# Scores and long products of the last two layers as half-height row tiles, in pairs on two banks, with a schedule written out over the batches

## The edit

Scores now contract 48 rows (50 with the two rows of the maximum) instead of 96 (98), and sit in rows 0 to 63 or 64 to 127 of the array, by head. The probability score of a step and the shift score 26 steps ahead lie on opposite halves, and write to different banks. Each 128-row product of O, f, i, g and H becomes two 64-row products: for the first half of the list the upper rows go to bank 0 and the lower rows to bank 1, then the other way round. Gates keep both column chunks at once. The tables of steps are new: each job has a step and the number of batches by which it comes late (gates i and g two batches, f one to two, state update at steps 47 and 48 two batches late); normalized x has a buffer of its own, and x_parts has two. The loop over the batches is gone: all steps are written out, so waits are on constants. The last batch's f, i, g and H follow the general table, where before they had a table of their own.

```diff
-LEAD = 27
-SHARED = {2: "T3", 4: "A0", 7: "A1", 9: "M1", 21: "M2", 23: "X0", 26: "X1", 31: "T0", 39: "M3", 46: "T1", 54: "M4",
-          58: "T2"}
-PIECES = (("O0", (10, 11)), ("O1", (14, 15)), ("H0", (29, 31)), ("H1", (33, 35)), ("f0", (36, 38, 39, 41)),
-          ("i0", (42, 43, 46, 47)), ("g0", (49, 51, 54, 55)), ("f1", (56, 58, 59, 61)), ("i1", (62, 63, 1, 3)),
-          ("g1", (6, 9, 17, 21)))
+LEAD = 26
+STRIP = 64
+TERM_ROWS = 3 * DH
+ROWS = TERM_ROWS + 2
+SHARED = {2: ("T3", 1), 5: ("A1", 1), 7: ("M1", 0), 22: ("X0", 1), 23: ("M2", 0), 25: ("X1", 1), 30: ("T0", 0),
+          34: ("T1", 0), 39: ("M3", 0), 47: ("A0", 0), 50: ("T2", 0), 55: ("M4", 0)}
+PIECES = {"O": ((1, 9), (1, 10), (1, 11), (1, 13)),
+          "i": ((2, 17), (2, 18), (2, 19), (2, 21), (2, 26), (2, 27), (2, 29), (2, 31)),
+          "g": ((2, 35), (2, 37), (2, 38), (2, 41), (2, 42), (2, 43), (2, 45), (2, 46)),
+          "H": ((1, 49), (1, 51), (1, 53), (1, 54)),
+          "f": ((1, 57), (1, 58), (1, 59), (1, 61), (1, 62), (2, 1), (2, 3), (2, 6))}
+ADDED = 14
+STATS, AGGREGATE, RSTD_AT, NORM = (15, 16), 17, 18, (19, 20)
+UPDATE = (47, 48)
+CUT_ACT = CUT_POOL = 49
...
+    def head_of(turn):
+        return turn % 4
+    def strip(head, rows):
+        return slice(STRIP * (head // 2), STRIP * (head // 2) + rows), head % 2
...
-                    nc.tensor.matmul(s2[st % 2], k_st[g][0:ROWS, head, kc * P:(kc + 1) * P], q_st[g][0:ROWS, head, :],
+                    at, slot = strip(head, ROWS)
+                    nc.tensor.matmul(s2[st % 2], k_st[g][at, slot, kc * P:(kc + 1) * P], q_st[g][at, slot, :],
                                      start=True, stop=True).then_inc(s["s2_full"], 1)
...
-                    nc.tensor.matmul(s1[st % 2], q_st[g][0:FULL, head, tile * P:(tile + 1) * P], k_st[g][0:FULL, head, :],
+                    at, slot = strip(head, TERM_ROWS)
+                    nc.tensor.matmul(s1[st % 2], q_st[g][at, slot, tile * P:(tile + 1) * P], k_st[g][at, slot, :],
                                      start=True, stop=True).then_inc(s["s1_full"], 1)
...
+            def run_piece(job, batch, n):
+                pieces = len(PIECES[job])
...
+                lists = [gate_terms(job, batch, c) if job in "fig" else row_terms((job, batch), c) for c in range(KC)]
+                size = 2 * len(lists[0]) // pieces
+                second = n >= pieces // 2
...
+                from_ = size * (n - pieces // 2 * second)
+                for i in range(from_, from_ + size):
+                    for j in range(2):
+                        c = 1 - j if second else j
+                        rows = slice(STRIP * j, STRIP * (j + 1))
+                        stationary, moving, to = lists[c][i]
+                        last = nc.tensor.matmul(to, stationary[rows], moving[rows], start=(not second and i == 0),
+                                                stop=(second and i == len(lists[c]) - 1))
```

More of the change, by code:

```diff
@@ L1287, in shared_index @@
[L1287 to L1295, removed]
+LEAD = 26
+STRIP = 64
+TERM_ROWS = 3 * DH
+ROWS = TERM_ROWS + 2
+STACK_IN = 8 * 16
+SHARED = {2: ("T3", 1), 5: ("A1", 1), 7: ("M1", 0), 22: ("X0", 1), 23: ("M2", 0), 25: ("X1", 1), 30: ("T0", 0),
+          34: ("T1", 0), 39: ("M3", 0), 47: ("A0", 0), 50: ("T2", 0), 55: ("M4", 0)}
@@ new lines, with timeline, shared_job @@
+PIECES = {"O": ((1, 9), (1, 10), (1, 11), (1, 13)),
[4 rows of a table added]
+PIECE_AT = {st: (job, n, delta) for job, at in PIECES.items() for n, (delta, st) in enumerate(at)}
+ADDED = 14
+STATS, AGGREGATE, RSTD_AT, NORM = (15, 16), 17, 18, (19, 20)
+UPDATE = (47, 48)
+CUT_ACT = CUT_POOL = 49
+def timeline():
+    return [(st, b) for b in range(-1, B + 2) for st in range(STEPS) if b >= 0 or st >= STEPS - LEAD]
+def shared_job(st, b):
+    if st not in SHARED:
+        return None
+    job, delta = SHARED[st]
+    if job[0] == "M":
+        n = NG * b + int(job[1])
+        return (job, n) if 0 <= n < NG * B and b < B else None
+    return (job, b - delta) if 0 <= b - delta < B else None
@@ L1298, in heads, with long_piece @@
+def long_piece(st, b):
+    if st not in PIECE_AT:
+        return None
+    job, n, delta = PIECE_AT[st]
+    return (job, b - delta, n) if 0 <= b - delta < B else None
+SHARED_ORDER = [j for j in (shared_job(*t) for t in timeline()) if j]
+PARTED_ORDER = [j for j in SHARED_ORDER if j[0][0] in "MAX"]
+LONG_ORDER = [p[:2] for p in (long_piece(*t) for t in timeline()) if p and p[2] == 0]
 def heads(m, sb):
@@ L1301, in heads @@
     c_parts = m["c_parts"]
-    q_st = [sb(f"q_stack{g}", [P, GH, S], F32R) for g in range(NG)]
-    k_st = [sb(f"k_stack{g}", [P, GH, S], F32R) for g in range(NG)]
+    q_st = [sb(f"q_stack{g}", [P, GH // 2, S], F32R) for g in range(NG)]
+    k_st = [sb(f"k_stack{g}", [P, GH // 2, S], F32R) for g in range(NG)]
     prob = sb("prob", [P, 2, GH, S])
@@ L1307, in heads @@
     attn = sb("attn", [P, ST, D])
+    xn = sb("xn", [P, ST, D])
     inv = sb("inv", [P, ST, GH])
     attn_parts = sb("attn_parts", [P, 2, KC, S], F32R)
-    x_parts = sb("x_parts", [P, 2, KC, S], F32R)
+    x_parts = [sb(f"x_parts{n}", [P, 2, KC, S], F32R) for n in range(2)]
     minus_max = sb("minus_max", [P, 2, ST, GH])
@@ L1314, in heads @@
     c2 = sb("c2", [P, KC, S])
-    gate = {k: sb(f"gate_{k}", [P, S]) for k in "fig"}
+    gate = {k: sb(f"gate_{k}", [P, KC, S]) for k in "fig"}
     xwo = sb("xwo", [P, ST, D])
@@ L1365, in apart @@
[L1365 to L1397, removed]
+        return 0 <= b < B
@@ L1399, in heads, with apart, shared_bank, done @@
+    def apart(job):
+        return {"A1": 0, "X1": 1}.get(job[0]) if job[1] == B - 1 and job[0] != "M1" else None
+    def shared_bank(job):
+        return shared if apart(job) is None else s1[apart(job)]
+    def done(order, job):
+        return order.index(job) + 1
     with nc.Block() as block:
@@ L1456, in _ @@
                 load_values(0, g)
[L1457 to L1466, removed]
+            for n in range(NG * B):
+                shift(n)
+                if n + 3 < NG * B:
+                    load((n + 3) // NG, (n + 3) % NG)
+                    load_values((n + 3) // NG, (n + 3) % NG)
         @block.scalar
@@ new lines, in _ @@
+            nc.scalar.activation(c_parts[:, 0], c2[:, :, :], ACT.Identity).then_inc(s["state_hi"], 1)
+            for st, b in timeline():
+                if attends(b):
+                    n = STEPS * b + st
+                    kc, head = st % 16 // 4, head_of(st)
+                    act.wait_ge(s["s2_full"], n + 1)
+                    wait(act, s["burst_done"], n // 4 - 1)
+                    nc.scalar.activation(prob[:, kc % 2, head, :], s2[st % 2], ACT.Exp, scale=0.25).then_inc(s["exp_done"], 1)
+                group = NG * b + st // 16
+                if st % 16 == 1 and 1 <= group <= NG * B:
@@ L1531, in _ @@
-            walk(step, act.Fori)
+                        to = attn_parts if job[0][0] == "A" else x_parts[job[1] % 2]
+                        nc.scalar.activation(to[:, 0, c, :], shared_bank(job)[:, :], ACT.Identity).then_inc(s["shared_hi"], 1)
+                piece = long_piece(st, b)
+                if piece and piece[0] != "O" and piece[2] == len(PIECES[piece[0]]) - 1:
+                    job, batch, _ = piece
+                    at = done(LONG_ORDER, (job, batch))
+                    if job == "f":
+                        act.wait_ge(s["state_new"], 2 * (batch + 1))
+                    if job == "H" and 0 < batch < B - 1:
+                        act.wait_ge(s["xwo_out"], 16 * batch)
+                    for c in range(KC):
+                        act.wait_ge(long_full[c], at)
+                        if job == "H":
+                            to = m["last_xwo"] if batch == B - 1 else xwo
+                            nc.scalar.activation(to[:, 2 * c:2 * c + 2, :],
+                                                 long_banks[c][:, :].rearrange("p (t d) -> p t d", d=D),
+                                                 ACT.Identity).then_inc(s["long_free"], 1)
+                        else:
+                            nc.scalar.activation(gate[job][:, c, :], long_banks[c][:, :], ACT.Tanh, bias=bias[job][:, c:c + 1],
+                                                 scale=1.0 if job == "g" else 0.5).then_inc(s["long_free"], 1)
+                    if job == "H" and batch < B - 1:
+                        act.wait_ge(s["long_free"], 2 * at)
+                        act.dma_start(m["o_scr"][batch:batch + 1].rearrange("o (t p) d -> p (o t) d", p=P),
+                                      xwo[:, :, :]).then_inc(s["xwo_out"], 16)
@@ L1533, in _ @@
+                if st == CUT_ACT and exists(b - 2):
+                    for c in range(KC):
+                        act.wait_ge(s["state_new"], 2 * (b - 2) + 3 + c)
+                        nc.scalar.activation(c_parts[:, 0, c], c2[:, c, :], ACT.Identity).then_inc(s["state_hi"], 1)
+            act.wait_ge(s["xwo_out"], 16 * (B - 1))
         @block.vector
```

(75 more changed lines are left out.)

349 lines of the change are left out of this document (115 added, 234 removed).

## The program it belongs to

```python
def _L1_xattn_ref(query, key, value, W_q, b_q, W_k, b_k, W_v, b_v, W_o, b_o):
    ...
    scores = jnp.einsum('bhqd,bhkd->bhqk', Q, K) / jnp.sqrt(jnp.float32(D_K))
    probs = jax.nn.softmax(scores, axis=-1)
    attn = jnp.einsum('bhqk,bhkd->bhqd', probs, V)
    attn = attn.transpose(0, 2, 1, 3).reshape(B, S, D_MODEL)
    return attn @ W_o.T + b_o

def _L1_ffn_ref(x, wf, uf, bf, wi, ui, bi, wc, uc, bc, wo, uo, bo, in_c):
    def step(c, xt):
        ft = jax.nn.sigmoid(xt @ wf.T + c @ uf.T + bf)
        it = jax.nn.sigmoid(xt @ wi.T + c @ ui.T + bi)
        gt = jnp.tanh(xt @ wc.T + c @ uc.T + bc)
        c = ft * c + it * gt
        return (c, None)
    c_final, _ = lax.scan(step, c0, x)
    h = jnp.tanh(jnp.einsum('tbi,oi->tbo', x, wo) + c_final @ uo.T + bo)
    return h
...
x = x + _L1_xattn_ref(_layernorm(x, axis=-1), ctx_1024, ctx_1024, ...)
x = x + _L1_ffn_ref(_layernorm(x, axis=-1), ...)
```

## Where the time went without the edit

| | before |
|---|---|
| time, median of 3 runs | 1282.49 us (1282.23 to 1285.28) |
| the profiled execution's own time | 1282.51 us |
| its span | 1280.7 us |
| TensorE busy | 1022.3 us (80%) |
| VectorE busy | 886.8 us (69%) |
| ScalarE busy | 682.4 us (53%) |
| mean granted TensorE clock | 0.924 |

### Profiler output for the unedited kernel

One profiled execution on the slowest core, in us unless ns is written; L12 is line 12 of the kernel. 1 busy time (PEld: TensorE's weight loads), 2 busy tenths in 40 slices (PEclk: granted clock), 3 DMA queues, 4 the chain that ended last, 5 costly groups with the idle time before them and its releaser, 6 DMA issues. The chain is left out here.

```text
span 1280.7 us, 19457 instructions
## 1 busy us (share of the span) xinstructions
PE 1022.3 (80%) x5497; PEld 673.2 (53%) x5504; DVE 886.8 (69%) x1705; ACT 682.4 (53%) x1150; POOL 251.2 (20%) x283
## 2 busy tenths in 40 slices
PE   1899999980664676237999999999999999999880
PEld 0687888870221344113455656656566565665570
DVE  5578888885697689147777686776867768675326
ACT  4455555552664574104665566566665666556432
POOL 3124444452110455060000010010100001000013
PEclk9999999995898689657999999999999999999985
DMA  6533333320010022233222222222222222210007
GB/s 199 186 105 104 103 103 103 104 87 8 25 30 16 0 74 91 98 86 89 83 75 74 70 60 82 65 69 69 63 77 65 68 70 63 77 39 19 0 15 236
DMA packets 79694, 97.64 MB, mean 76 GB/s; under 512 B 39328, under 2 KB 60704, under 8 KB 75552
## 3 DMA queue, kind: packets, MB, share of 16 engines
q1 hardware_dynamic: 74208, 91.25, 23.5%
q10 hardware_dynamic: 5440, 5.83, 1.3%
HBM read 66.40 MB, written 30.15 MB: 75 GB/s over the span
## 5 line engine op out<-in xcount | busy, mean ns | idle before, releaser
L1561 DVE TENSOR_REDUCE heads_minus_max<-banks 128x1 f32<-128x512 f32 x512 | 341.8, 686 | 178.0 <-PE banks L1692 175.7
L1483 ACT ACTIVATE heads_prob<-banks 128x512 f32<-128x512 f32 x512 | 293.1, 595 | 193.3 <-PE banks L1680 183.0
L1692 PE MATMUL banks<-heads_k_stack,heads_q_stack 96*128 96x512 f32 x512 | 216.0, 427 | 44.0 <-DMA heads_k_stack<-k_scratch 39.8
L1680 PE MATMUL banks<-heads_q_stack,heads_k_stack 98*128 98x512 f32 x512 | 221.0, 433 | 8.2 <-DMA heads_q_stack<-heads_shift_lo 7.0
L1680 PEld LDWEIGHTS banks<-heads_q_stack,heads_k_stack 98*128 98x128 f32 x512 | 96.7, 189 | 120.4 <-ACT heads_prob L1483 93.9
L1692 PEld LDWEIGHTS banks<-heads_k_stack,heads_q_stack 96*128 96x128 f32 x512 | 100.3, 196 | 75.7 <-DMA heads_k_stack<-k_scratch 40.8
L1705 PE MATMUL banks<-heads_prob,heads_values 128*32 128x512 f32 x1024 | 136.4, 605 | 1.2 <-ACT heads_prob L1483 0.4
L1651 POOL TENSOR_TENSOR heads_var_eps<-heads_mv,heads_eps_c 128x4 f32<-128x4 f32 x8 | 1.6, 199 | 556.5 <-DVE heads_mv L1622 556.5
L1664 PE MATMUL banks<-heads_x_parts,weights 128*128 128x512 f32 x288 | 85.7, 410 | 2.3 <-DVE heads_x_parts L1580 2.3
L1664 PE MATMUL banks<-c_parts,weights 128*128 128x512 f32 x288 | 84.8, 407 | 0.0
L1664 PEld LDWEIGHTS banks<-heads_x_parts,weights 128*128 128x128 f32 x288 | 53.1, 193 | 24.8 <-ACT heads_xwo L1508 5.9
(11 more groups left out here) (235 smaller groups left out, 1728.9 us busy)
## 6 DMA issues: line engine op xcount, KB each, us to landing
heads_q_stack<-q_scratch SPq DMA_DIRECT2D x64, 256.0 KB
heads_k_stack<-k_scratch SPq DMA_DIRECT2D x64, 256.0 KB
mask_in<-in_mask SPq DMA_DIRECT2D x8, 1024.0 KB, 5.6
k_scratch<-attend_k SPq DMA_DIRECT2D x64, 128.0 KB
v_scratch<-attend_v SPq DMA_DIRECT2D x32, 168.0 KB, 5.9
heads_values<-v_scratch SPq DMA_DIRECT2D x32, 168.0 KB, 12.6
ctx_in<-in_ctxT SPq DMA_DIRECT2D x8, 512.0 KB, 6.4
x<-in_x SPq DMA_DIRECT2D x8, 512.0 KB, 6.7
```

Source lines behind the costliest of these rows:

```text
L1483: nc.scalar.activation(prob[:, kc % 2, head, :], s2[st % 2], ACT.Exp, scale=0.25).then_inc(s["exp_done"], 1)
L1561: nc.vector.tensor_reduce(minus_max[:, ahead // 16 % 2, tile, head:head + 1], s1[st % 2], AX_X, ALU.max, negate=True).then_inc(s["max_done ...
L1680: nc.tensor.matmul(s2[st % 2], k_st[g][0:ROWS, head, kc * P:(kc + 1) * P], q_st[g][0:ROWS, head, :], start=True, stop=True).then_inc(s["s2 ...
L1692: nc.tensor.matmul(s1[st % 2], q_st[g][0:FULL, head, tile * P:(tile + 1) * P], k_st[g][0:FULL, head, :], start=True, stop=True).then_inc(s ...
```

## A guess before measuring

TensorE's instruction stream sets the pace; with VectorE's uneven work a step falls from 1.25 to about 1.12 us, 58 us over seven batches, against some 5 us of tail, net about -55 us: 1225 us, range 1190 to 1252.

## On the chip

Slower: a run takes 2.2% more time than it did.

The changed kernel takes 1313.62 us (median of four executions, 1302.02 to 1321.12) against 1282.53 us beside it: a ratio of 1.0225, 95% interval 1.0166 to 1.0283. It is slower by 31 us, where 57 us less was forecast. The profiled execution is the fastest of the four: 1302.02 us, span 1300.2 us, mean granted clock 0.900 (before 0.924). The other three have 0.886, 0.887 and 0.877 at 1312.88, 1314.35 and 1321.12 us; they were not traced.

A forecast was written before the change was run, and what follows sets the result against it.

The forecast's parts named there:

- The halves overlap, and a pair costs 0.23 us instead of 0.47: On TensorE, a step's two scores on opposite halves and banks overlap as column tiles do: 0.23 us instead of 0.47.
- So a step falls to 1.12 us, 8 us per batch, 58 us in all: Steady-state step falls from 1.25 to about 1.12 us: 0.13 x 64 = 8 us per batch, 58 us for seven full batches.
- The transposes change the tile's shape and cost a little: Twelve transposes per batch now change the tile shape, raising TensorE's need from about 1.02 to an estimated 1.05 us per step.
- VectorE's work is uneven, and with two score banks TensorE can't run ahead: VectorE needs 0.88 us per step on average, but unevenly; two score banks hold TensorE at 1.12 us instead of 1.05.
- The clock is 1.00 and stays so: Prices came from the kernel before's steady stretch, with TensorE, VectorE and ScalarE all at full granted clock.
- The tail grows by some 5 us: At the kernel's end, the last batch's gates come two batches late, which adds some 5 us.
- Slower only if the halves don't overlap, at 1470 us: Half-height tiles don't overlap: scores save nothing, doubled products cost 24 us per batch, around 1470 us; slower was given 0.10.

## Review

### Why the prediction was wrong

It forecast 1225 us, 57 us less than before, though its terms, 58 us of gain and 5 of tail, add up to 53; measured were 1313.6 us, 31 us more than before. The main cause of the outcome: of the 58 us that seven batches should have gained, 6.3 came, since most of what the pairs free on TensorE became waits and costs of their neighbours, and the stretch behind the last score grew by more than that, from 82.0 to 102.2 us. There the new tables leave gates i and g of the last batch but one to be done (9.2 us more of products), and TensorE waits 10.9 us longer, since a gate keeps both banks until both are read and the last layer's products wait for the state. With the new tables this stretch was 101.0 to 102.5 us in each run that left the order of the gates alone; with score pairs in the old tables it was 81.5 us. With the gates placed earlier, and as many of their products behind the last score as before the change, it was still 95.1 us, so the waits are the larger part.

- *The halves overlap, and a pair costs 0.23 us instead of 0.47*: right. Both scores start within 0.01 us of each other. With both scores forced onto one half, a batch took 85.2 instead of 78.6 us.
- *So a step falls to 1.12 us, 8 us per batch, 58 us in all*: this is the step that failed. A middle batch fell from 79.7 to 78.6 us, 1.23 us per step, and batches 1 to 7 together gained 6.3 us. In the forecast's own terms, TensorE's work came to (78.6 - 8.2) / 64 = 1.10 us per step instead of 1.05, and its waits to 8.2 / 64 = 0.13 us instead of the 0.07 allowed. The pairs free about 64 x 0.235 = 15 us of TensorE per batch. Of these, 7.0 us became waits (8.2 instead of 1.2 us in one batch: for the exponential ahead of the output products, for the maxima, for the readers of the transposes' bank). The twelve transpose jobs take back most of what the pairs save beside them, about 2.5 us: pair and transposes took 0.86 us from start to start, where scores and transposes had taken 0.89 (0.39 of it for the transposes, now 0.53). About 1.6 us goes to a short stretch at half clock (1.2 GHz) that each of batches 3 to 6 has behind its longest wait; batch 2, with the same instructions and no such stretch, took 77.0 us. The rest, some 3 us, is not assigned.
- *The transposes change the tile's shape and cost a little*: right, 0.03 us per step or 1.9 us per batch was put on it, and about 2.5 measured. The Trainium skill, page "TensorEngine Tiling (Array Packing)", section "Key Properties", says that changing the tiling mode drains the engine. The traces agree: 0.33 us from a pair to transposes and 0.42 us to full-height products, against 0.24 us to half-height products. With score pairs alone among full-height products, TensorE needed 78.3 us for a batch besides its waits, against 78.5 before, at 0.98 of the clock instead of 1.00: nearly all of the saving was gone.
- *VectorE's work is uneven, and with two score banks TensorE can't run ahead*: right, and larger than thought. The longest wait, 1.95 us by the trace, stood behind the second half of the state update. Its third operation took 1.64 us while GpSimd split the first half, and 0.69 us otherwise. On that point the Trainium skill, page "SBUF — State Buffer", section "SBUF: two separate sides", says that VectorE and GpSimd share a port pair that one of them holds for a whole instruction, on VectorE's side also for an operation with two SBUF inputs against a GpSimd one that reads SBUF; this row agrees. Moving that half five steps later left 0.5 us of this wait, and a batch at full clock took 75.6 instead of 77.0 us; but other batches were granted less of the clock, and batches 2 to 7 together took 465.6 us instead of 465.1.
- *The clock is 1.00 and stays so*: taken over from the steady stretch of the kernel before without a reason. In the first two batches TensorE was granted 0.67 and 0.87 of its clock, before 0.97 and 1.00. Batch 0 grew from 60.6 to 73.6 us, where the forecast had it unchanged. With products added that nobody reads it took 65.2 us at 0.95. In another run the same instructions took 64.0 us at 0.85. The start is 7.4 us earlier than before, so the opening cost 5.6 us net.
- *The tail grows by some 5 us*: mis-sized, 20.2 us measured: 9.2 us more of gate products, 6.2 us of waits ahead of them, 4.7 us of waiting for the state ahead of the last layer, where the kernel before had put 3.0 us of the last projection's products.
- *Slower only if the halves don't overlap, at 1470 us*: that way wasn't taken; the kernel got slower with the overlap working.

These terms give the profiled execution: +5.6 in the opening, -6.3 in batches 1 to 7, +20.2 in the tail, 1300 us of span against 1281. The median lies 11.6 us above it. The fastest execution has the highest granted clock and the slowest the lowest (0.900 and 0.877 for 1302 and 1321 us), which points to the clock, but where it was lost in the slower ones is not shown. With the added products in the first two batches executions lay within 7 us instead of 19.

### What to carry to other kernels

When the pace-setting engine is relieved, price its new waits step by step and not by the mean load of the next engine: here 15 us per batch became 1. Ask what a schedule leaves behind the last piece of the main loop, since work that is late by one more round is paid there in full. And a matmul shape pays or loses with its neighbours: half-height pairs among full-height products saved next to nothing here, and among half-height ones about 8 of 15 us per batch.

### What the runs showed of the hardware

- Half-height tiles on two banks run side by side: starts 0.01 us apart or less, with the length of one.
- TensorE busy for 86.33 of 91.8 us with half-height scores that couldn't pair up was granted 0.50 of its clock throughout; the full-height scores of the kernel before, busy for 58.75 of 60.6 us at the same place, had 0.97. Busy time in the profile alone didn't tell which clock was granted: at a lower clock the same work is busy for longer, 282 matmuls of that first batch for 56.21, 66.67 and 86.33 us at 0.85, 0.67 and 0.50.
- The same instructions took 73.6 us in one execution and 64.0 us in another, at 0.67 and 0.85 of the clock; executions of the changed kernel differ by 19 us, those of the kernel before by 3 us.
- A table that left TensorE no products in thirteen steps of each batch went with a granted clock of 0.88 in a middle batch instead of 0.98, and 84.5 us on average instead of 78.6, with the same work in it.
